# Attention scores of two heads as row-tiled products on the upper and lower 64 rows

## What was changed

Each head's q_hi, q_lo, k_hi and k_lo now lie only in the head's own 64 rows, so that every split is one operation over all 128 rows. The copy of k_hi into the other half (`k_double`, ScalarE) goes; `k_low` on GpSimd goes from four operations to one. The scores of the two heads of one query tile are issued together as six products of 64 rows each: for each of the three terms hi·hi, hi·lo, lo·hi, one on the upper rows and one on the lower rows, into two different banks. The tile order within a head pair becomes query tile first, head second, and scores are issued two tiles ahead, in pairs, in place of three.

```diff
-        AHEAD = 3
+        AHEAD = 2
...
-                    pool.wait_ge(s_khi, (it * HP + p + 1) * 2)
-                    for i in range(4):
-                        a, r, to = i // 2, halves[i // 2], halves[(i + 1) // 2 % 2]
-                        if i >= 1:
-                            pool.wait_ge(s_klo, (it * HP + p) * 4 + i)
-                        pool.tensor_tensor(k_lo[to, p % 2, a, :], k_sum[r, :],
-                                           k_hi[r, p % 2, a, :].bitcast(F32), ALU.subtract)\
-                            .then_inc(s_klo, 1)
+                    pool.wait_ge(s_khi, it * HP + p + 1)
+                    pool.tensor_tensor(k_lo[:, p % 2, :], k_sum[:], k_hi[:, p % 2, :].bitcast(F32),
+                                       ALU.subtract).then_inc(s_klo, 1)
...
-                    for a, r in enumerate(halves):
-                        act.activation(q_st[r, p % 2, a, :], psA[r, :], ACT.Identity,
-                                       bias=u_col[r, p:p + 1]).then_inc(s_qhi, 1)
-
-                def k_double(it, p):
-                    for a, r in enumerate(halves):
-                        act.wait_ge(s_khi, (it * HP + p) * 2 + a + 1)
-                        act.activation(k_hi[halves[1 - a], p % 2, a, :], k_hi[r, p % 2, a, :].bitcast(F32),
-                                       ACT.Copy).then_inc(s_kdup, 1)
+                    act.activation(q_hi[:, p % 2, :], psA[:], ACT.Identity, bias=u_col[:, p:p + 1])\
+                        .then_inc(s_qhi, 1)
...
-                        dve.scalar_tensor_tensor(out=q_st[halves[1 - a], p % 2, a, :], in0=psA[r, :],
...
+                    dve.scalar_tensor_tensor(out=q_lo[:, p % 2, :], in0=psA[:], scalar=u_col[:, p:p + 1],
+                                             in1=q_hi[:, p % 2, :].bitcast(F32), op0=ALU.add,
+                                             op1=ALU.subtract).then_inc(s_qlo, 1)
...
                 def scores(it, j):
-                    w, a, t = j // 8, j % 8 // T, j % T
-                    if j % T == 0:
-                        pe.wait_ge(s_qlo, (it * HP + w) * 2 + a + 1)
-                        pe.wait_ge(s_kdup, (it * HP + w) * 2 + a + 1)
-                        pe.wait_ge(s_klo, (it * HP + w) * 4 + 2 * a + 2)
-                    if j >= 3:
-                        pe.wait_ge(s_max, it * NT + j - 2)
-                    q = q_st[:, w % 2, a, t * P:(t + 1) * P]
-                    pe.matmul(psS[j % 3][:], q, k_hi[:, w % 2, a, :], start=True, stop=False)
-                    pe.matmul(psS[j % 3][:], q, k_lo[:, w % 2, a, :], start=False, stop=True)\
-                        .then_inc(s_S, 1)
+                    w, t = j // 8, j % 8 // 2
+                    if t == 0:
+                        pe.wait_ge(s_qlo, it * HP + w + 1)
+                        pe.wait_ge(s_klo, it * HP + w + 1)
+                    if j == 2:
+                        pe.wait_ge(s_vc, it * 2 * T + T)
+                    if j >= 2:
+                        pe.wait_ge(s_max, it * NT + j - 1)
+                    rows_t = slice(t * P, (t + 1) * P)
+                    for i, (q, k) in enumerate(((q_hi, k_hi), (q_hi, k_lo), (q_lo, k_hi))):
+                        for a, r in enumerate(halves):
+                            mm = pe.matmul(psS[(j + a) % 3][:], q[r, w % 2, rows_t], k[r, w % 2, :],
+                                           start=(i == 0), stop=(i == 2))
+                            if i == 2:
+                                mm.then_inc(s_S, 1)
...
-                        for j in range(AHEAD):
-                            if j == 2:
-                                pe.wait_ge(s_vc, it * 2 * T + T)
-                            scores(it, j)
+                        scores(it, 0)
                         for j in range(NT):
                             w, s = j // 8, j % 8
-                            if j + AHEAD < NT:
+                            if j % 2 == 0 and j + AHEAD < NT:
                                 scores(it, j + AHEAD)
                             transposes(it, j)
```

More of the change, by code:

```diff
@@ L334, in transformer @@
         N_PROB = 4
-        AHEAD = 3
+        AHEAD = 2
         x_hi = sb("x_hi", [P, S], F32R)
         x_lo = sb("x_lo", [P, S], F32R)
-        q_st = sb("q_st", [P, 2, 2, S], F32R)
+        q_hi = sb("q_hi", [P, 2, S], F32R)
+        q_lo = sb("q_lo", [P, 2, S], F32R)
         k_sum = sb("k_sum", [P, S])
-        k_hi = sb("k_hi", [P, 2, 2, S], F32R)
-        k_lo = sb("k_lo", [P, 2, 2, S], F32R)
+        k_hi = sb("k_hi", [P, 2, S], F32R)
+        k_lo = sb("k_lo", [P, 2, S], F32R)
         v_tok = sb("v_tok", [P, T, HP // 2 * P])
@@ L378, in transformer @@
         s_q, s_qhi, s_qlo = sem("q"), sem("q_hi"), sem("q_lo")
-        s_k, s_ksum, s_khi, s_kdup, s_klo = sem("k"), sem("k_sum"), sem("k_hi"), sem("k_dup"), sem("k_lo")
+        s_k, s_ksum, s_khi, s_klo = sem("k"), sem("k_sum"), sem("k_hi"), sem("k_lo")
         s_v, s_vc = sem("v"), sem("vc")
@@ L511, in _ @@
                 pool.reg_mov(prev, B)
-                klo_turns = Turns(pool, s_klo, 4, 4)
+                klo_turns = Turns(pool, s_klo)
                 rec_turns, r_turns, hn_turns = Turns(pool, s_rec), Turns(pool, s_r), Turns(pool, s_hn)
@@ L613, in exponential @@
                     act.wait_ge(s_max, it * NT + j + 1)
-                    w = j // 8
+                    w, n = j // 8, j % 2 * T + j % 8 // 2
                     act.activation(prob[:, j % N_PROB, :], prob[:, j % N_PROB, :], ACT.Exp, scale=-1.0,
                                    bias=neg_max[:, j % N_PROB:j % N_PROB + 1],
-                                   accum_out=sums[:, w % 2, j % 8:j % 8 + 1]).then_inc(s_exp, 1)
+                                   accum_out=sums[:, w % 2, n:n + 1]).then_inc(s_exp, 1)
                 def copy_even(it, j):
-                    w, a, t = j // 8, j % 8 // T, j % T
+                    w, t, a = j // 8, j % 8 // 2, j % 2
                     act.wait_ge(s_T, it * NT + j + 1)
@@ L657, in _ @@
                         q_high(it, 0)
-                        k_double(it, 0)
                         act.wait_ge(s_pv, it * HP + 2)
@@ L672, in _ @@
                                 q_high(it, w + 1)
-                            if s == 2 and w + 1 < HP:
-                                k_double(it, w + 1)
                             if s == 4 and w >= 1:
@@ L716, in q_low @@
                 def q_low(it, p):
-                    for a, r in enumerate(halves):
-                        dve.wait_ge(s_qhi, (it * HP + p) * 2 + a + 1)
-                        dve.scalar_tensor_tensor(out=q_st[halves[1 - a], p % 2, a, :], in0=psA[r, :],
-                                                 scalar=u_col[r, p:p + 1],
-                                                 in1=q_st[r, p % 2, a, :].bitcast(F32),
-                                                 op0=ALU.add, op1=ALU.subtract).then_inc(s_qlo, 1)
+                    dve.wait_ge(s_qhi, it * HP + p + 1)
+                    dve.scalar_tensor_tensor(out=q_lo[:, p % 2, :], in0=psA[:], scalar=u_col[:, p:p + 1],
+                                             in1=q_hi[:, p % 2, :].bitcast(F32), op0=ALU.add,
+                                             op1=ALU.subtract).then_inc(s_qlo, 1)
                 def k_high(it, p):
@@ L726, in k_high @@
                     if p >= 1:
-                        dve.wait_ge(s_klo, (it * HP + p) * 4)
+                        dve.wait_ge(s_klo, it * HP + p)
                     dve.tensor_tensor(k_sum[:], psB[:], kr_feat[:, p, :], ALU.add).then_inc(s_ksum, 1)
                     dve.wait_ge(s_ksum, it * HP + p + 1)
-                    for a, r in enumerate(halves):
-                        dve.tensor_copy(k_hi[r, p % 2, a, :], k_sum[r, :]).then_inc(s_khi, 1)
+                    dve.tensor_copy(k_hi[:, p % 2, :], k_sum[:]).then_inc(s_khi, 1)
                 def least(it, j):
-                    w, a = j // 8, j % 8 // T
+                    w, a = j // 8, j % 2
                     score_turns.wait()
@@ L1028, in _ @@
                             if n == 2:
-                                pe.wait_ge(s_qlo, it * HP * 2 + 2)
+                                pe.wait_ge(s_qlo, it * HP + 1)
                             project_v(n, v_bank[n])
                         spread_rec(it, 0)
-                        for j in range(AHEAD):
-                            if j == 2:
-                                pe.wait_ge(s_vc, it * 2 * T + T)
-                            scores(it, j)
+                        scores(it, 0)
                         for j in range(NT):
                             w, s = j // 8, j % 8
-                            if j + AHEAD < NT:
+                            if j % 2 == 0 and j + AHEAD < NT:
                                 scores(it, j + AHEAD)
@@ L1064, in _ @@
                             if (w, s) == (2, 4):
-                                pe.wait_ge(s_qlo, (it * HP + 4) * 2)
+                                pe.wait_ge(s_qlo, it * HP + 4)
```

(6 more changed lines are left out.)

## The computation

```python
L, H, D, DH, DF = (4, 16, 128, 64, 512)
for i in range(L):
    qkv = h @ W_qkv[i]
    q, k, val = jnp.split(qkv, 3, axis=-1)
    ...
    kr = (r @ W_r[i]).reshape(s_len, H, DH)
    AC = jnp.einsum('bqhd,bkhd->bhqk', q + u, k)
    BD = jnp.einsum('bqhd,khd->bhqk', q + v, kr)
    prob = jax.nn.softmax((AC + BD) * inv_sqrt_d, axis=-1)
    vec = jnp.einsum('bhqk,bkhd->bqhd', prob, val).reshape(b, s_len, H * DH)
    h = layer_norm(h + vec @ W_o[i], ln1_g[i], ln1_b[i])
    ff = jax.nn.relu(h @ W_ff1[i] + b_ff1[i]) @ W_ff2[i] + b_ff2[i]
    h = layer_norm(ff, ln2_g[i], ln2_b[i])
```

## The kernel as it stood

| what | value |
|---|---|
| median of 3 executions | 2559.41 us (2556.31 to 2560.35) |
| span of the profiled execution | 2551.5 us |
| TensorE matmul (PE) busy | 2445.7 us, 96% |
| TensorE weight load (PEld) busy | 1632.6 us, 64% |
| VectorE (DVE) busy | 1759.7 us, 69% |
| ScalarE (ACT) busy | 1780.5 us, 70% |
| GpSimd (POOL) busy | 930.3 us, 36% |
| mean granted TensorE clock | 0.979 |

### One profiled run, no edit

How to read it: one execution, slowest core, us unless ns; L and a number is a source line. 1 busy time by engine, 2 the same in 40 slices (tenths; PEclk the granted TensorE clock), 3 DMA queues, 4 the chain that set the end, 5 groups by cost and what they waited for, 6 DMA issues and landing times. The chain is left out here.

```text
span 2551.5 us, 45701 instructions
## 1 busy us (share of the span) xinstructions
PE 2445.7 (96%) x13516; PEld 1632.6 (64%) x13516; DVE 1759.7 (69%) x4418; ACT 1780.5 (70%) x3701; POOL 930.3 (36%) x806
## 2 busy tenths in 40 slices
PE   7999999999999999999999999999999999987998
PEld 3656566665666666665666666656666666656997
DVE  7767777676767676777767676767767777774224
ACT  5767777777868676777768687767767686843452
POOL 5434343433434343434344344434343433422000
PEclk8999999999999999999999999999999999997999
DMA  2000000001000000010000000000000000030000
GB/s 78 14 11 1 2 1 1 2 9 35 5 12 1 2 1 2 1 34 10 9 7 1 2 1 2 1 35 9 9 7 1 2 1 2 1 92 2 1 0 17
DMA packets 36409, 27.44 MB, mean 11 GB/s; under 512 B 10744, under 2 KB 32640, under 8 KB 35584
## 3 DMA queue, kind: packets, MB, share of 16 engines
q1 hardware_dynamic: 36096, 23.64, 3.2%
HBM read 22.59 MB, written 1.05 MB: 9 GB/s over the span
## 5 line engine op out<-in xcount | busy, mean ns | idle before, releaser
L738 DVE CUSTOM_DVE_ANT_0 prob<-bank,kr_bias 128x512 f32<-128x512 f32 x1024 | 695.8, 685 | 435.0 <-PE bank L922 424.2
L615 ACT ACTIVATE prob<-prob,neg_max 128x512 f32<-128x512 f32 x1024 | 737.3, 720 | 248.8 <-DVE neg_max L738 231.0
L526 POOL TENSOR_TENSOR k_lo<-k_sum,k_hi 64x512 fp32r<-64x512 f32 x512 | 653.7, 1277 | 516.3 <-DVE k_hi L731 486.1
L930 PE MATMUL bank<-ident,prob 128*128 128x128 f32 x4096 | 615.3, 273 | 1.8
L930 PEld LDWEIGHTS bank<-ident,prob 128*128 128x128 f32 x4096 | 502.1, 139 | 154.1 <-issue 20.7
L947 PE MATMUL bank<-prob_t,v_tok 128*64 128x512 f32 x2064 | 557.3, 622 | 3.2 <-issue 3.1
L921 PE MATMUL bank<-k_hi,q_st 128*128 128x512 f32 x1024 | 483.7, 472 | 0.0
L622 ACT ACTIVATE prob_t<-bank 128x512 f32<-128x512 f32 x512 | 301.6, 589 | 151.9 <-PE bank L930 149.2
L922 PE MATMUL bank<-k_lo,q_st 128*128 128x512 f32 x1024 | 402.5, 393 | 0.0
L745 DVE COPY prob_t<-bank 128x512 f32<-128x512 f32 x512 | 351.5, 686 | 37.3 <-PE bank L930 37.3
L921 PEld LDWEIGHTS bank<-k_hi,q_st 128*128 128x128 f32 x1024 | 192.9, 188 | 251.7 <-DVE neg_max L738 123.8
(11 more groups left out here) (173 smaller groups left out, 2905.5 us busy)
## 6 DMA issues: line engine op xcount, KB each, us to landing
prob_t<-in_L_attn_W_qkv SPq DMA_DIRECT2D x4, 1024.0 KB, 5.5
o_w<-in_L_attn_W_o SPq DMA_DIRECT2D x5, 512.0 KB, 3.8
f_w<-in_L_attn_W_ff SPq DMA_DIRECT2D x10, 256.0 KB, 2.7
kr_feat<-in_L_attn_W_r SPq DMA_DIRECT2D x4, 512.0 KB, 3.3
prob_t<-in_L_attn_W_qkv SPq DMA_DIRECT2D x4, 512.0 KB, 6.6
kr_bias<-in_L_ffn_W SPq DMA_DIRECT2D x1, 2048.0 KB, 8.7
kr_bias<-in_L_ffn_W SPq DMA_DIRECT2D x4, 512.0 KB, 9.7
h_tok<-in_L_attn_x SPq DMA_DIRECT2D x4, 256.0 KB, 4.0
```

The lines of the kernel that those rows point to most:

```text
L526: pool.tensor_tensor(k_lo[to, p % 2, a, :], k_sum[r, :], k_hi[r, p % 2, a, :].bitcast(F32), ALU.subtract)\
L615: act.activation(prob[:, j % N_PROB, :], prob[:, j % N_PROB, :], ACT.Exp, scale=-1.0, bias=neg_max[:, j % N_PROB:j % N_PROB + 1], accum_ou ...
L738: dve.tensor_tensor_reduce(prob[:, j % N_PROB, :], psS[j % 3][:], kr_bias[:, 2 * w + a, :], -SCALE, 3e38, ALU.add, ALU.min, neg_max[:, j % ...
L930: mm = pe.transpose(psT[j % 2][:, n * P:(n + 1) * P], prob[:, j % N_PROB, n * P:(n + 1) * P], ident[:])
```

## Expected

The prediction took TensorE to bound the attention part. Likeliest were 90 us off the products and 10 us back from pairing, lookahead and operand effects, giving about 2480 us, range 2420 to 2590.

## Timing with the edit

The edit cost 1.9% of the run time.

The changed kernel takes 2608.12 us (median of 4 executions, 2605.92 to 2609.16) against 2559.88 us for the kernel before in the same session (2556.31 to 2562.48): ratio 1.0187, 95% interval 1.0172 to 1.0201, 48 us slower. 2480 us was forecast.

A forecast was written before the change was run, and what follows sets the result against it.

The forecast's parts named there:

- The bound: Attention part: TensorE, busy 96% of the span, sets the time, so its time per score tile counts almost in full.
- The overlap: Score products: upper and lower row halves overlap as column halves do, so six products take three steps of 0.23 us.
- The named way to slower: Score products: row halves do not overlap, 0.46 us more per pair, near 2795 us; chance of slower overall 0.23.
- the price of the shape: Score pairs on TensorE: entering and leaving the half-height form costs an estimated 0.1 us each.
- The time of a tile before: Score tile of two 512-column products on TensorE: 0.47 to 0.56 us, two tiles 0.94 to 1.12 us.
- The rest of the loss: Score issue: pairs two tiles ahead waiting for one minimum, against earlier operands and freer queues, about +10 us in sum.

## Afterwards

### Why the prediction was wrong

- **The bound was right.** The prediction held that TensorE bounds the attention part. TensorE is busy for 95% of the span after the change. Taking 155 us of work from VectorE, 285 us from ScalarE and 490 us from GpSimd gained nothing in the steady work: with full-height products in pairs, seven head pairs of a sequence took 110.13 us with the light splits and 110.16 us with the heavy ones.
- **The overlap was right.** The prediction took from P·V, whose column halves overlap, that the row halves would too. They do: six products go in three steps of 0.23 us, and they do so even when all products of the upper rows are listed before those of the lower rows. The named way to slower, halves one after the other at 2795 us, did not occur: the kernel did become slower, but by another way.
- **The term that failed is the price of the shape.** The prediction put 0.1 us on entering the 64-row form and 0.1 us on leaving it, an estimate that no row of the kernel before showed, and took 90 us off for the row products. In the trace of the changed kernel, an entry from a full-shape product costs 0.200 us and an exit 0.164 us on average (0.152 us median), beyond regular steps. Only after P·V, where the shape changes anyway, is the entry free (0.203 us before and after). Over the attention part, three steps per pair of tiles in place of four save 117.8 us, and entries and exits cost 67.0 and 81.0 us: a loss of 30 us, some 6 us of it beyond the median exit and most likely waits. By time, the row products lose 24 us: the kernel before with only the new order and the shorter lookahead took 2584.12 us, the changed one 2608.12 us, and for seven head pairs 110.16 and 111.60 us, 23 us over 16 sequences. So a gain of 90 us was forecast where 24 us were lost. This is the main cause: the gain of the overlap is spent on changing the shape of the array for every pair of tiles. Shown by experiment: with one of the four products of a pair cut to 64 rows and nothing else changed, the kernel in the new order went from 2584.12 to 2735.65 us, 0.30 us for each of 512 pairs; with three full-height products in place of the three steps of row halves, seven head pairs fell from 111.60 to 104.57 us, 0.25 us per pair.
- **The time of a tile before was misread too.** The prediction put a score tile at 0.47 to 0.56 us, the upper figure from the 0.33 us between its two products after P·V, and so the saving per pair at 0.05 to 0.23 us. That gap is not what a tile adds. Between plain transposes, where no shape changes, it is 0.31 us as well (860.85 to 861.16), because the first product starts 0.03 us after the last transpose; two tiles and their eight transposes still took 1.80 us, four steps of 0.231 us and eight of 0.109 us. With four steps as the time before, the prediction's own 0.2 us of shape leave 0.03 us per pair, 16 us, of the 90 us forecast.
- **P·V held the price, but not in that gap.** From P·V to the second score product it takes 0.52 + 0.33 us, about 0.20 us more than regular steps of 0.43 and 0.23 us. Half of this lies ahead of the first product, where the prediction did not count.
- **The rest of the loss was named but mis-sized.** Pairs two ahead, each waiting for one minimum, together with the earlier operands were put at +10 us. The kernel before with only the order in pairs and the lookahead of two took 26 us more than before. 16 us of it lie in the steady work of seven head pairs per sequence (1.00 us each); the rest lies in the step from one sequence to the next, and what makes it was not taken apart. With the lookahead cut to two and tiles left single, the kernel took 2588.34 us, 30 us more than before, of which 9 us lie in the steady work.

### What to carry to other kernels

Count the changes of the array's shape before counting saved products. Here one there-and-back cost 0.25 to 0.32 us in time, more than the one step of 0.23 us that row tiling saved. By these numbers a tiled group should save two steps or more each time it is entered, or stand where the shape changes anyway; no run here tried either. Take the price from a place in the trace where one shape already follows another, and measure it from regular step to regular step, not from one gap alone. When work moves earlier or in pairs, check what the lookahead loses: one tile less cost 30 us here in total, though most of it in the steps from one sequence to the next, where more than the lookahead may have a part.

### What the runs showed of the hardware that was not expected

- Upper and lower row halves run down their own lists: listing all upper products before all lower ones left three steps in each of the 512 groups, and the time (2609.35 against 2608.12 us).
- The step from one sequence to the next goes together with instruction loads. Most kernels here moved about 2.45 MB on the instruction queue q8, and within a layer it was 3.3 to 5.1 us on average from the start of the last transpose of a sequence to the first product of the next. The kernel with three full products per pair moved 0.23 MB there, and at 8 of the 12 such places TensorE did not stop; at the other four it stopped for 2.7 to 4.1 us without a q8 load. From the eighth head pair of a sequence to the first of the next it took 27.89 us in place of 31.29 us, about 50 us over the kernel that lie outside the steady work on scores. That the loads make the stop was not tested by itself.
- After such a stop the granted clock was 0.50 (1.2 GHz) in the stretch from 895.5 to 898.5 us of the kernel with four full products per pair and light splits, and steps of projections lay 0.43 us apart in place of 0.23. That kernel and the one with the same four products and heavy splits have the same steady work, seven head pairs in 110.13 and 110.16 us. They ended 24 us apart (2608.39 and 2584.12 us): the first stopped longer between sequences (5.14 against 3.68 us on average within a layer) and spent 99.0 us of the attention part at 0.50, the second 54.6 us.
